# One conditioned attention layer on one core: the last tile's weighting shared by three engines, the alpha product put first in the projection, and the last two tiles reordered

## The chip, the cores and the metric

One core of a Trainium2 chip. The metric is device time in microseconds of one execution; the medians below are over separate runs, and the profile is one more execution, recorded by the hardware profiler. Engines: TensorE (PE, its weight loads PEld), VectorE (DVE), ScalarE (ACT), GpSimd (POOL) and SyncE (SP, which issues DMAs).

## The reference

Input `x` is (2, 1024, 256), 2048 tokens; there are 16 heads of 64. Each token attends to four keys: one made from a conditioning vector of its batch, and those of its left neighbour, itself and its right neighbour.

```
q = x @ WQ + bq ; k = x @ WK + bk ; ak = ax @ WK + bk ; av = ax @ WV + bv
K = [ak, k[l-1], k[l], k[l+1]] ;  V = [av, k[l-1], k[l], k[l+1]]
alphas = softmax(q . K / 8)          # four numbers per token and head
att = sum_j alphas[j] * V[j]         # 1024 numbers per token
out = x + att @ WO + bo
```

All is in float32. The neighbour rows serve as keys and as values.

## The kernel before, in words

The tokens are cut into 16 tiles (NT) of 128; a tile fills the 128 partitions. Matrix products use split operands: each factor is a high part plus the rest (`hi`, `lo`), and `three` (L585 to L588) issues hi*hi, lo*hi and hi*lo. The keys of a tile lie in `keys` in three copies: shifted down, in place, shifted up; the shifted ones come by SP's DMAs.

For each tile t:

- TensorE makes keys (`key`) and queries (`query` 0, 1, 2, in three column blocks). Before a query block starts, ScalarE writes the bias into its bank (`seed_q`, L319); the query waits for that.
- VectorE multiplies query and keys (`multiply`, L463), sums per head (L506), takes the softmax (L516 to L534) and writes `alpha`: 48 weights of the neighbours, 16 of the conditioning row.
- GpSimd multiplies 34 of the 48 head blocks of the keys by their alpha (L275) and adds the three shifts (L278, L282). ScalarE does the other 14 heads, one by one (`weigh`, L333, in pieces of 4, 4 and 6).
- TensorE transposes `alpha` (L726); ScalarE copies it out (`alpha_t`, L386). TensorE transposes the weighted sum in two halves (`turn` 0 and 1, L683); ScalarE copies the high part out (`high`, L344), VectorE the rest (`low`, L469).
- TensorE multiplies by WO in two halves (`project` 0 and 1, 12 products each), on a bank in which ScalarE has first put `x` (`seed`, L424). The **alpha product** (L701, two float32 passes of 256 columns) adds the conditioning row and the biases: transposed alpha times a small matrix `m_ext`. ScalarE copies the bank to `y` (L405) and SP stores it.

The order is written out by hand, one list per engine, over an iteration i in which several tiles are under way. TensorE's list in iteration i: transpose of alpha of tile i-1; `query(i, 2)`; `turn(i-2, 0)`, `turn(i-2, 1)`; `project(i-3, 1)`, which ends with the alpha product; `query(i+1, 0)`; `key(i+3)`; `project(i-2, 0)`; `query(i+1, 1)`. ScalarE's: `seed_q(i, 2)`; copy of alpha of tile i-1; `keep_key(i+2, 1)`; four weightings of tile i-1; `high(i-2, 0)` and `(i-2, 1)`; `seed_q(i+1, 0)`; four weightings; `y` of tile i-3; six weightings; seed of the output bank of tile i-2; `seed_q(i+1, 1)`; exponentials; `keep_key(i+3, 0)`. Every engine works through its list in order. The output bank is one for all tiles but the last, which uses a query bank that is free by then.

The last tile (15) is weighted otherwise: VectorE takes the first two shifts in two halves of 8 heads (L567, then the adds L575 and L578), ScalarE all 16 heads of the third shift.

Of the kernel before, what the change touches and what calls it, by code (L numbers as in the profile page):

```python
# [7 lines left out]
ALU = mybir.AluOpType  # L8
# [4 lines left out]
def program(nc, x, xt, cols, wq, wqt, bq, wk, bk, wv, wo, bo, out):  # L13
    B, L, C = x.shape
    E = wq.shape[1]
    H, D = 16, 64
# [37 lines left out]
    with ExitStack() as ctx:  # L54
# [3 lines left out]
        def sem(name):  # L58
            return ctx.enter_context(nc.semaphore(name))
# [78 lines left out]
        s_seed, s_p2, s_y = sem("s_seed"), sem("s_p2"), sem("s_y")  # L138
        s_lastw, s_last01, s_lastatt = sem("s_lastw"), sem("s_last01"), sem("s_lastatt")

        def row(v):
            return v.rearrange("(a n) -> a n", a=1)
# [98 lines left out]
        def _(pool):  # L241
# [20 lines left out]
            for t in range(NT - 1):  # L262
# [21 lines left out]
                if t == 0:  # L284
                    pool.wait_ge(s_wohi, 1)
                    pool.tensor_tensor(wo_lo[:, :, :], wo_raw[:, :, :], wo_hi[:, :, :].bitcast(F32),
                                       ALU.subtract).then_inc(s_wolo, 1)

        @block.scalar
        def _(act):  # L290
            act.dma_start(xt_raw[:, 0, :, 0:GT // 2], xt_cols[:, :, 0:GT // 2]).then_inc(s_xt0, 16)
# [29 lines left out]
            def weigh(t, k0, k1):  # L321
                if not 0 <= t < NT:
                    return
                if t == NT - 1:
                    k0, k1 = k0 * H // ACT_HEADS, k1 * H // ACT_HEADS
                heads = range(SHIFTS * H - (H if t == NT - 1 else ACT_HEADS) + k0,
                              SHIFTS * H - (H if t == NT - 1 else ACT_HEADS) + k1)
                for k in heads:
                    if k == heads[0]:
                        act.wait_ge(s_alpha, t + 1)  # L330
                        after(act, s_att, t - 1)
                    c0 = k * D - 2 * E
                    ins = act.activation(weighted[:, t % 2, 2, c0:c0 + D], keys[:, t % RING, 2, c0:c0 + D],  # L333
                                         ACT.Copy, scale=alpha[:, t % 2, S0 + k:S0 + k + 1])
                    if t == NT - 1:
                        ins.then_inc(s_lastatt, 1)
                    elif k == SHIFTS * H - 1:
                        ins.then_inc(s_wact, 1)

            def high(t, n):  # L340
                act.wait_ge(s_at[n], t + 1)
# [34 lines left out]
            for i in range(NT + 3):  # L376
                if i < NT:
                    if i == 1:
                        act.wait_ge(s_abias, 1)
                    if i > 0:  # L380
                        seed_q(i, 2)
                if 0 <= i - 1 < NT:
                    t = i - 1
                    act.wait_ge(s_alt, t + 1)
                    after(act, s_p2, t - 2)
                    act.activation(alpha_t[:, t % 3, :], at_ps[1][0:ONE + 1, 0:P], ACT.Copy).then_inc(s_altsb, 1)  # L386
                if i + 2 < NT:
# [12 lines left out]
                if 0 <= i - 3 < NT:  # L400
                    t = i - 3
                    act.wait_ge(s_p2, t + 1)
                    if t >= 2:
                        act.wait_ge(s_out[t % 2], 16 * (t // 2))
                    act.activation(y[:, t % 2, :], out_bank(t)[:, 0:C], ACT.Copy).then_inc(s_y, 1)  # L405
                weigh(i - 1, 8, ACT_HEADS)
                if i % GROUP == 0 and 2 <= i // GROUP + 1 < NG:
                    high_x(i // GROUP + 1)
                if i == 2:
                    act.wait_ge(s_m, 1)  # L410
                    act.wait_ge(s_m0, 1)
                    for b in range(B):
                        act.activation(m_ext[0:H, b, :], out_ps[32 * b:32 * b + H, 0:C], ACT.Copy).then_inc(s_msb, 1)
                if 0 <= i - 2 < NT:
                    t = i - 2
                    act.wait_ge(s_x[(t // GROUP) % 2], 16 * (t // GROUP // 2 + 1))
                    if t == 0:
                        act.wait_ge(s_mone, B)
                        act.wait_ge(s_msb, B)
                    if t == NT - 1:  # L420
                        act.wait_ge(s_qk, NQ * NT)
                    else:
                        after(act, s_y, t)
                    act.activation(out_bank(t)[:, 0:C], x_raw[:, (t // GROUP) % 2, t % GROUP, :], ACT.Copy).then_inc(s_seed, 1)  # L424
                if i + 1 < NT:
                    seed_q(i + 1, 1)
                if i < NT:
                    act.wait_ge(s_below, i + 1)
                    act.activation(q_ps[2][:, PROBS:PROBS + NS], q_ps[2][:, BELOW:BELOW + NS], ACT.Exp,
                                   scale=SCALE).then_inc(s_exp, 1)  # L430
                if i + 3 < NT:
                    keep_key(i + 3, 0)

        @block.vector
        def _(dve):
# [128 lines left out]
            for n in range(2):  # L564
                heads = slice(n * H // 2, (n + 1) * H // 2)
                for s in range(2):
                    dve.tensor_tensor(weighted[:, t % 2, s, n * HALF:(n + 1) * HALF].rearrange("p (h d) -> p h d", d=D),  # L567
                                      keys[:, t % RING, s, n * HALF:(n + 1) * HALF].rearrange("p (h d) -> p h d", d=D),
                                      alpha[:, t % 2, S0 + s * H:S0 + (s + 1) * H][:, heads].unsqueeze(2)
                                      .broadcast_to([P, H // 2, D]), ALU.mult).then_inc(s_lastw, 1)  # L570
            low(NT - 2, 0)
            for n in range(2):
                now = weighted[:, t % 2, :, n * HALF:(n + 1) * HALF]
                dve.wait_ge(s_lastw, 2 * (n + 1))
                dve.tensor_tensor(now[:, 0, :], now[:, 0, :], now[:, 1, :], ALU.add).then_inc(s_last01, 1)  # L575
                dve.wait_ge(s_last01, n + 1)
                dve.wait_ge(s_lastatt, (n + 1) * H // 2)
                dve.tensor_tensor(now[:, 0, :], now[:, 0, :], now[:, 2, :], ALU.add).then_inc(s_att, 1)  # L578
            low(NT - 2, 1)
            low(NT - 1, 0)  # L580
            low(NT - 1, 1)

        @block.tensor
        def _(pe):
# [88 lines left out]
            def turn(t, n):  # L673
                if t < NT - 1:
                    pe.wait_ge(s_att, t + 1)
                else:
                    pe.wait_ge(s_att, NT + n)
                after(pe, s_lo[n], t)
                if n == 1:
                    pe.wait_ge(s_altsb, min(t + 2, NT))  # L680
# [3 lines left out]
                ins.then_inc(s_at[n], 1)  # L684

            def project(t, n):
                pe.wait_ge(s_lo[n], t + 1)
                if n == 0:
                    pe.wait_ge(s_seed, t + 1)
                    if t == 0:  # L690
                        pe.wait_ge(s_wolo, 1)
                for c in range(n * EC // 2, (n + 1) * EC // 2):
                    ins = three(out_bank(t)[:, 0:C], at_hi[:, t % 2, c, :], at_lo[:, t % 2, c, :],
                                wo_hi[:, c, :], wo_lo[:, c, :], False)
                ins.then_inc(s_o[n], 1)
                if n == 1:
                    pe.wait_ge(s_altsb, t + 1)
                    if t == 0:
                        pe.wait_ge(s_msb, B)
                        pe.wait_ge(s_mone, B)  # L700
                    pe.matmul(out_bank(t)[:, 0:C], alpha_t[:, t % 3, :], m_ext[:, t // TB, :],  # L701
                              start=False, stop=True, skip_group_check=True).then_inc(s_p2, 1)


            pe.wait_ge(s_zeros, 1)
# [10 lines left out]
            score_first()  # L716
            key(2)

            for i in range(NT + 3):
                if 0 <= i - 1 < NT:  # L720
                    t = i - 1
                    pe.wait_ge(s_alpha, t + 1)
# [6 lines left out]
                if i == 0:  # L729
                    pe.wait_ge(s_wv, 16)  # L730
                    cond_columns(wv_raw, s_av)
                if 0 <= i - 2 < NT:
                    turn(i - 2, 0)
                    turn(i - 2, 1)
                if 0 <= i - 3 < NT:
                    project(i - 3, 1)
                if i + 1 < NT:
                    query(i + 1, 0)
# [1 line left out]
                    key(i + 3)  # L740
                if i == 1:
                    make_m()
                if 0 <= i - 2 < NT:
                    project(i - 2, 0)
                if i + 1 < NT:
                    query(i + 1, 1)


# [29 lines left out]
```

## Time and profile before

| | |
|---|---|
| runs | 214.32, 215.55, 214.32 us; median 214.32 |
| profiled execution | 215.18 us; span 213.4 us, first to last instruction |
| mean granted TensorE clock | 0.944 of 2.4 GHz |
| busy share of the span | PE 90%, PEld 81%, DVE 78%, POOL 68%, ACT 63% |
| chain that ended last, by engine | PE 73%, DVE 13%, ACT 6%, DMA 3%, issue 3% |

The busy share is an average over stages with different limits: loading and set-up (to about 45 us), the middle, and the end, where no keys and queries are left to compute. A start time counts from the first instruction of the span. The chain is followed back from the last instruction to what released it, step by step; the row of a wait names the idle time ahead of the instruction and the engine and line that ended it.

### The profile page before, as it was taken

What the parts mean: (1) busy time and instruction counts of PE and PEld (TensorE: products, weight loads), DVE (VectorE), ACT (ScalarE), POOL (GpSimd) and SP (SyncE); (2) the same over time, 40 slices, a digit from 0 to 9 for tenths busy, and PEclk for the clock granted to TensorE, in tenths of its full rate; (3) what the DMA queues carried; (4) which work ended last, traced back from release to release, by engine and by line L of the source; (5) the groups of instructions that cost most, each with busy time, mean ns of one, the idle gap of its engine ahead of it and who ended that gap; (6) DMA issues with size and microseconds to landing.
All of it is one profiled execution on the core that took longest, in us unless ns stands there. A gap on an engine that the chain in (4) does not pass through costs nothing.

```text
span 213.4 us, 3564 instructions
## 1 busy us (share of the span) xinstructions
PE 192.2 (90%) x1157; PEld 173.6 (81%) x1157; DVE 165.6 (78%) x208; ACT 135.2 (63%) x419; POOL 144.9 (68%) x61
## 2 busy tenths in 40 slices
PE   7899919997979999999999999999999969777585
PEld 5599418986868989899998989898999969666474
DVE  0742281099589989999989899999989899999830
ACT  2650201717467859795969697786959596684830
POOL 1920200094899999899897979898987979996000
PEclk9976985759999999999999999999999999996999
DMA  6967199761546252852647170728345261000000
GB/s 175 406 206 202 41 270 336 230 204 34 167 122 174 65 156 74 247 146 81 187 133 197 30 221 21 204 57 255 102 132 143 80 182 43 25 0 26 28 18 31
DMA packets 15094, 29.09 MB, mean 136 GB/s; under 512 B 2690, under 2 KB 9347, under 8 KB 15076
## 3 DMA queue, kind: packets, MB, share of 16 engines
q1 hardware_dynamic: 14512, 28.06, 44.1%
q10 hardware_dynamic: 564, 0.81, 1.2%
q8 instruction: 9, 0.15, 0.3%
q14 instruction: 9, 0.07, 0.1%
HBM read 9.99 MB, written 2.10 MB: 57 GB/s over the span
## 4 chain that ended last, share of the span: by engine, by line
PE 73%; DVE 13%; ACT 6%; DMA 3%; issue 3%; DVEq 0%; ACTq 0%
PE bank L586 20%; PE bank L588 19%; PE bank L587 19%; DVE bank L506 6%; PE bank L683 5%; PE bank L637 4%; ACT weighted L333 3%; DVE qk L463 3%; PE bank L701 2%; DMA xt_raw<-in_xt 2%; DVE at_lo L469 2%; PE bank L669 2%; DVE qk L484 1%; PE bank L726 1%; ACT keys L311 1%
## 5 line engine op out<-in xcount | busy, mean ns | idle before, releaser
L275 POOL TENSOR_TENSOR weighted<-keys,alpha 128x2176 f32<-128x2176 f32 x15 | 59.5, 3969 | 20.7 <-DVE alpha L534 20.4
L333 ACT ACTIVATE weighted<-keys,alpha 128x64 f32<-128x64 f32 x226 | 58.8, 344 | 0.0
L463 DVE TENSOR_TENSOR qk<-bank,keys 128x1152 f32<-128x1152 f32 (+1 forms) x45 | 53.0, 1219 | 3.5 <-PE bank L588 3.0
L506 DVE TENSOR_REDUCE bank<-qk 128x48 f32<-128x3072 f32 x16 | 53.6, 3350 | 0.1
L282 POOL TENSOR_TENSOR weighted<-weighted 128x1024 f32<-128x1024 f32 x15 | 36.0, 2401 | 14.1 <-ACT weighted L333 13.8
L586 PE MATMUL bank<-wo_hi,at_hi 128*128 128x256 f32 x128 | 37.9, 296 | 8.5 <-ACT bank L424 8.5
L586 PE MATMUL bank<-wq_hi,xt_hi 128*128 128x384 f32 (+3 forms) x98 | 37.3, 381 | 7.2 <-DVE wq_lo L512 4.3
L278 POOL TENSOR_TENSOR weighted<-weighted 128x1024 f32<-128x1024 f32 x15 | 37.0, 2464 | 1.2
L587 PE MATMUL bank<-wo_hi,at_lo 128*128 128x256 f32 x128 | 36.0, 282 | 0.0
L588 PE MATMUL bank<-wo_lo,at_hi 128*128 128x256 f32 x128 | 36.0, 281 | 0.0
L586 PEld LDWEIGHTS bank<-wo_hi,at_hi 128*128 128x128 f32 x128 | 24.2, 189 | 11.0 <-issue 10.6
L587 PE MATMUL bank<-wq_hi,xt_lo 128*128 128x384 f32 (+3 forms) x98 | 33.1, 338 | 0.0
L588 PE MATMUL bank<-wq_lo,xt_hi 128*128 128x384 f32 (+3 forms) x98 | 33.1, 338 | 0.0
L311 ACT ACTIVATE keys<-bank 128x512 f32<-128x512 f32 x32 | 18.9, 593 | 15.0 <-PE bank L588 15.0
L319 ACT ACTIVATE bank<-bias 128x384 f32<-128x384 f32 (+2 forms) x48 | 22.0, 463 | 8.6 <-DVE alpha L534 8.6
L586 PEld LDWEIGHTS bank<-wq_hi,xt_hi 128*128 128x128 f32 x98 | 19.8, 202 | 9.0 <-DVE wq_lo L512 4.4
L586 PE MATMUL bank<-wk_hi,xt_hi 128*128 128x512 f32 x60 | 25.4, 423 | 0.0
L587 PE MATMUL bank<-wk_hi,xt_lo 128*128 128x512 f32 x60 | 25.0, 416 | 0.0
L588 PE MATMUL bank<-wk_lo,xt_hi 128*128 128x512 f32 x60 | 24.9, 415 | 0.0
L587 PEld LDWEIGHTS bank<-wo_hi,at_lo 128*128 128x128 f32 x128 | 24.4, 190 | 0.4
L588 PEld LDWEIGHTS bank<-wo_lo,at_hi 128*128 128x128 f32 x128 | 24.4, 190 | 0.0
L469 DVE TENSOR_TENSOR at_lo<-bank,at_hi 128x512 fp32r<-128x512 f32 x32 | 21.7, 682 | 2.6 <-ACT at_hi L344 1.8
(82 smaller groups left out, 282.0 us busy)
## 6 DMA issues: line engine op xcount, KB each, us to landing
keys<-keys SPq DMA_DIRECT2D x32, 448.0 KB, 4.4
x_raw<-in_x SPq DMA_DIRECT2D x4, 512.0 KB, 4.1
out<-y SPq DMA_DIRECT2D x16, 128.0 KB, 2.5
keys<-keys SPq DMA_DIRECT2D x32, 60.0 KB, 4.1
xt_raw<-in_xt SPq DMA_DIRECT2D x3, 512.0 KB, 4.4
keys<-in_wqt SPq DMA_DIRECT2D x1, 1028.0 KB, 11.3
weighted<-in_wk SPq DMA_DIRECT2D x2, 512.0 KB, 4.9
weighted<-in_wq SPq DMA_DIRECT2D x2, 512.0 KB, 8.0
```

What stands on the lines that cost most here:

```text
L275: pool.tensor_tensor(now.rearrange("p (h d) -> p h d", d=D), of.rearrange("p (h d) -> p h d", d=D), a, ALU.mult).then_inc(s_wm, 1)
L278: pool.tensor_tensor(weighted[:, t % 2, 0, :], weighted[:, t % 2, 0, :], weighted[:, t % 2, 1, :], ALU.add).then_inc(s_w01, 1)
L282: pool.tensor_tensor(weighted[:, t % 2, 0, :], weighted[:, t % 2, 0, :], weighted[:, t % 2, 2, :], ALU.add).then_inc(s_att, 1)
L311: act.activation(keys[:, j % RING, CENTRE, n * HALF:(n + 1) * HALF], k_ps[n][:, :], ACT.Copy).then_inc(s_ksb, 1)
L319: act.activation(q_ps[n][:, 0:c1 - c0], bias[:, c0:c1], ACT.Copy).then_inc(s_qbias, 1)
L333: ins = act.activation(weighted[:, t % 2, 2, c0:c0 + D], keys[:, t % RING, 2, c0:c0 + D], ACT.Copy, scale=alpha[:, t % 2, S0 + k:S0 + k + 1])
L463: dve.tensor_tensor(qk[:, :, c0:c1], q, keys[:, t % RING, :, c0:c1], ALU.mult).then_inc(s_qk, 1)
L469: dve.tensor_tensor(at_lo[:, t % 2, half, :], at_ps[n][:, :].rearrange("p (k t) -> p k t", t=P), at_hi[:, t % 2, half, :].bitcast(F32), AL ...
L506: dve.tensor_reduce(s[:, 1:, :], qk[:, :, :].rearrange("p s (h d) -> p s h d", d=D), AX_X, ALU.add).then_inc(s_score, 1)
L586: pe.matmul(out_ap, hi, w_hi, start=first, stop=False, skip_group_check=True)
L587: pe.matmul(out_ap, lo, w_hi, start=False, stop=False, skip_group_check=True)
L588: return pe.matmul(out_ap, hi, w_lo, start=False, stop=last, skip_group_check=True)
```

## The change

Three edits. (1) The last tile: VectorE weights all three shifts of heads 0 to 7 and then of heads 8 and 9 (`weight_last`); GpSimd weights two shifts of heads 10 to 15 and adds; ScalarE weights the third shift of these six heads, all in one piece, ahead of `high` of tile 14. (2) The alpha product moves from the end of `project(t, 1)` to the front of `project(t, 0)`, for every tile; `y` then waits for `s_o[1]` (the last product of `project(t, 1)`) in place of `s_p2`. (3) TensorE's end: both halves of `project(13)` come before the transpose of alpha of tile 15; then `turn(14)`, `turn(15, 0)`, `project(14, 0)`, `turn(15, 1)`, `project(14, 1)`, `project(15)`. ScalarE seeds the banks of tiles 14 and 15 one behind the other.

```diff
+    DHEADS = 10
...
@@ gpsimd, behind its loop
+            t = NT - 1
...
+            pool.wait_ge(s_alpha, NT)
...
+            pool.tensor_tensor(now, of, a.unsqueeze(3).broadcast_to([P, 2, H - DHEADS, D]), ALU.mult).then_inc(s_endm, 1)
...
+            pool.tensor_tensor(now[:, 0, :], now[:, 0, :], now[:, 1, :], ALU.add).then_inc(s_end01, 1)
...
+            pool.wait_ge(s_endact, 1)
+            pool.tensor_tensor(now[:, 0, :], now[:, 0, :], now[:, 2, :], ALU.add).then_inc(s_endatt, 1)
@@ scalar, weigh(t, k0, k1)
                 if t == NT - 1:
-                    k0, k1 = k0 * H // ACT_HEADS, k1 * H // ACT_HEADS
+                    if k0 > 0:
+                        return
+                    heads = range(2 * H + DHEADS, SHIFTS * H)
@@ scalar, the loop
-                    after(act, s_p2, t - 2)
+                    after(act, s_o[1], t - 2)
...
-                    act.wait_ge(s_p2, t + 1)
+                    act.wait_ge(s_o[1], t + 1)
...
-                if 0 <= i - 2 < NT:
-                    t = i - 2
+                for t in (i - 2,) if 0 <= i - 2 < NT - 2 else (NT - 2, NT - 1) if i == NT else ():
@@ vector, behind its loop
+            weight_last(0, 0, H // 2)
+            low(NT - 2, 0)
             low(NT - 2, 1)
+            weight_last(1, H // 2, DHEADS)
             low(NT - 1, 0)
             low(NT - 1, 1)
@@ tensor, turn(NT - 1, n)
-                    pe.wait_ge(s_att, NT + n)
+                    pe.wait_ge(s_lastatt, n + 1)
+                    if n == 1:
+                        pe.wait_ge(s_endatt, 1)
@@ tensor, project(t, n)
                 if n == 0:
                     pe.wait_ge(s_seed, t + 1)
+                    pe.wait_ge(s_altsb, t + 1)
...
                     pe.matmul(out_bank(t)[:, 0:C], alpha_t[:, t % 3, :], m_ext[:, t // TB, :],
-                              start=False, stop=True, skip_group_check=True).then_inc(s_p2, 1)
+                              start=False, stop=False, skip_group_check=True)
+                pe.wait_ge(s_lo[n], t + 1)
@@ tensor, the loop
-            for i in range(NT + 3):
+            for i in range(NT + 1):
...
-                if 0 <= i - 3 < NT:
+                if 0 <= i - 3 < NT - 3:
                     project(i - 3, 1)
...
-                if 0 <= i - 2 < NT:
+                if 0 <= i - 2 < NT - 2:
                     project(i - 2, 0)
+                if i - 2 == NT - 3:
+                    project(NT - 3, 1)
...
+            turn(NT - 1, 0)
+            project(NT - 2, 0)
+            turn(NT - 1, 1)
+            project(NT - 2, 1)
+            project(NT - 1, 0)
+            project(NT - 1, 1)
```

`weight_last(n, h0, h1)` is one product over three shifts and the heads h0 to h1, and two adds, each waiting for the instruction before it.

## Rows read from the trace of the kernel before

**Rows 1.** Windows: bounds, length, busy (count) of PE, PEld, DVE, ACT, POOL, PEclk.

```profile
100.00:110.00 10.00, 10.00 (x67) 9.37 (x67) 9.22 (x12) 7.63 (x26) 9.05 (x4) 1.00 0.58 172
```

**Rows 2.** Timeline (start, length, engine, line, [idle before]): transposes 2, 11, 12.

```profile
69.94 0.27 PE L726 MATMUL bank<-ident,alpha 128*128 128x128 f32 x1
...
159.30 0.27 PE L726 MATMUL bank<-ident,alpha 128*128 128x128 f32 x1
...
159.61 0.27 ACT L386 ACTIVATE alpha_t<-bank 65x128 f32<-65x128 f32 x1 [1.43 <-PE bank L726]
...
160.26 1.06 ACT L333 ACTIVATE weighted<-keys,alpha 128x64 f32<-128x64 f32 x4
...
161.22 1.06 ACT L344 ACTIVATE at_hi<-bank 128x512 fp32r<-128x512 f32 x2
...
162.17 0.49 ACT L319 ACTIVATE bank<-bias 128x384 f32<-128x384 f32 x1
...
162.49 0.60 PE L701 MATMUL bank<-m_ext,alpha_t 65*128 65x256 f32 x2
...
169.22 0.27 PE L726 MATMUL bank<-ident,alpha 128*128 128x128 f32 x1
```

**Rows 3.** Timeline, the one wait of a query for its bias seed.

```profile
62.99 0.49 ACT L319 ACTIVATE bank<-bias 128x384 f32<-128x384 f32 x1
...
63.53 0.19 PEld L586 LDWEIGHTS bank<-wq_hi,xt_hi 128*128 128x128 f32 x1 [1.71 <-ACT bank L319]
63.53 0.44 PE L586 MATMUL bank<-wq_hi,xt_hi 128*128 128x384 f32 x1 [1.48 <-ACT bank L319]
...
63.81 0.34 PE L587 MATMUL bank<-wq_hi,xt_lo 128*128 128x384 f32 x1
...
63.99 0.34 PE L588 MATMUL bank<-wq_lo,xt_hi 128*128 128x384 f32 x1
```

**Rows 4.** The chain of waits: start, us, what.

```profile
162.65 0.44 PE bank L701 x2
...
169.38 0.12 PE bank L726
```

**Rows 5.** Timeline of VectorE, products of tile 14 and last alpha.

```profile
177.46 3.48 DVE L463 TENSOR_TENSOR qk<-bank,keys 128x1152 f32<-128x1152 f32 x3
...
195.47 0.22 DVE L534 TENSOR_TENSOR alpha<-bank,inv 128x64 f32<-128x64 f32 x1
```

**Rows 6.** Timeline, a seed of the output bank and two projections behind one.

```profile
192.69 0.37 ACT L424 ACTIVATE bank<-x_raw 128x256 f32<-128x256 f32 x1
...
193.21 0.36 PE L586 MATMUL bank<-wo_hi,at_hi 128*128 128x256 f32 x1 [2.26 <-ACT bank L424]
...
202.09 0.36 PE L586 MATMUL bank<-wo_hi,at_hi 128*128 128x256 f32 x1 [2.50 <-ACT bank L424]
```

**Rows 7.** Windows, the stretch with the lower clock (the 0.50 is PEclk).

```profile
194.00:197.25 3.25, 2.93 (x15) 2.64 (x14) 3.11 (x9) 1.19 (x6) 1.41 (x1) 0.50 0.00 0
```

**Rows 8.** Timeline of the tail, before: weighting, turns, last copy.

```profile
195.73 2.50 DVE L567 TENSOR_TENSOR weighted<-keys,alpha 128x512 f32<-128x512 f32 x4
...
199.51 0.69 DVE L578 TENSOR_TENSOR weighted<-weighted 128x512 f32<-128x512 f32 x1
...
203.58 1.03 PE L683 MATMUL bank<-ident,weighted 128*128 128x128 f32 x8
...
210.83 0.38 ACT L405 ACTIVATE y<-bank 128x256 f32<-128x256 f32 x1 [3.66 <-PE bank L701]
```

**Rows 9.** Timeline of VectorE and GpSimd, the weighting with and without company.

```profile
88.38 1.21 DVE L490 TENSOR_TENSOR xt_lo<-xt_raw,xt_hi 128x1024 fp32r<-128x1024 f32 x1
...
88.54 4.76 POOL L275 TENSOR_TENSOR weighted<-keys,alpha 128x2176 f32<-128x2176 f32 x1
...
98.72 3.85 POOL L275 TENSOR_TENSOR weighted<-keys,alpha 128x2176 f32<-128x2176 f32 x1 [0.30 <-DVE alpha L534]
...
193.03 2.38 POOL L282 TENSOR_TENSOR weighted<-weighted 128x1024 f32<-128x1024 f32 x1
```

More of the change, by code:

```diff
@@ L287, in _ @@
                                        ALU.subtract).then_inc(s_wolo, 1)
+            t = NT - 1
+            now, of = (v[:, slot, 0:2, DHEADS * D:].rearrange("p s (h d) -> p s h d", d=D)
+                       for v, slot in ((weighted, t % 2), (keys, t % RING)))
+            a = alpha[:, t % 2, S0:S0 + 2 * H].rearrange("p (s h) -> p s h", h=H)[:, :, DHEADS:]
+            pool.wait_ge(s_alpha, NT)
+            pool.wait_ge(s_at[0], t - 1)
+            pool.wait_ge(s_at[1], t - 1)
+            pool.tensor_tensor(now, of, a.unsqueeze(3).broadcast_to([P, 2, H - DHEADS, D]), ALU.mult).then_inc(s_endm, 1)
+            now = weighted[:, t % 2, :, DHEADS * D:]
+            pool.wait_ge(s_endm, 1)
+            pool.tensor_tensor(now[:, 0, :], now[:, 0, :], now[:, 1, :], ALU.add).then_inc(s_end01, 1)
+            pool.wait_ge(s_end01, 1)
+            pool.wait_ge(s_endact, 1)
+            pool.tensor_tensor(now[:, 0, :], now[:, 0, :], now[:, 2, :], ALU.add).then_inc(s_endatt, 1)
         @block.scalar
@@ L324, in weigh @@
                 if t == NT - 1:
[L325 to L327 removed]
+                    if k0 > 0:
+                        return
+                    heads = range(2 * H + DHEADS, SHIFTS * H)
+                else:
+                    heads = range(POOL_HEADS + k0, POOL_HEADS + k1)
                 for k in heads:
@@ L563, in _, with weight_last @@
             dve.wait_ge(s_at[1], t - 1)
[L564 to L574, printed above, removed]
+            def weight_last(n, h0, h1):
+                now, of = (v[:, slot, :, h0 * D:h1 * D].rearrange("p s (h d) -> p s h d", d=D)
+                           for v, slot in ((weighted, t % 2), (keys, t % RING)))
+                a = alpha[:, t % 2, S0:S0 + SHIFTS * H].rearrange("p (s h) -> p s h", h=H)[:, :, h0:h1]
+                dve.tensor_tensor(now, of, a.unsqueeze(3).broadcast_to([P, SHIFTS, h1 - h0, D]), ALU.mult).then_inc(s_lastw, 1)
+                now = weighted[:, t % 2, :, h0 * D:h1 * D]
+                dve.wait_ge(s_lastw, n + 1)
                 dve.tensor_tensor(now[:, 0, :], now[:, 0, :], now[:, 1, :], ALU.add).then_inc(s_last01, 1)
                 dve.wait_ge(s_last01, n + 1)
-                dve.wait_ge(s_lastatt, (n + 1) * H // 2)
-                dve.tensor_tensor(now[:, 0, :], now[:, 0, :], now[:, 2, :], ALU.add).then_inc(s_att, 1)
+                dve.tensor_tensor(now[:, 0, :], now[:, 0, :], now[:, 2, :], ALU.add).then_inc(s_lastatt, 1)
+            weight_last(0, 0, H // 2)
+            low(NT - 2, 0)
             low(NT - 2, 1)
+            weight_last(1, H // 2, DHEADS)
             low(NT - 1, 0)
@@ L686, in project @@
             def project(t, n):
-                pe.wait_ge(s_lo[n], t + 1)
                 if n == 0:
                     pe.wait_ge(s_seed, t + 1)
[L690 to L696, printed above, removed]
                     pe.wait_ge(s_altsb, t + 1)
@@ L700, in project @@
                         pe.wait_ge(s_mone, B)
+                        pe.wait_ge(s_wolo, 1)
                     pe.matmul(out_bank(t)[:, 0:C], alpha_t[:, t % 3, :], m_ext[:, t // TB, :],
-                              start=False, stop=True, skip_group_check=True).then_inc(s_p2, 1)
+                              start=False, stop=False, skip_group_check=True)
+                pe.wait_ge(s_lo[n], t + 1)
+                for c in range(n * EC // 2, (n + 1) * EC // 2):
+                    ins = three(out_bank(t)[:, 0:C], at_hi[:, t % 2, c, :], at_lo[:, t % 2, c, :],
+                                wo_hi[:, c, :], wo_lo[:, c, :], False, c == EC - 1)
+                ins.then_inc(s_o[n], 1)
             pe.wait_ge(s_zeros, 1)
```

11 lines of the change are left out of this document (5 added, 6 removed).

## The prediction

> **What bounds the kernel now.** First the windows of the middle: from 100 to 110 us TensorE is busy for 10.00 of 10.00 us at full clock, VectorE 9.22, GpSimd 9.05, ScalarE 7.63 [rows 1]. A pipelined engine can look busy and still wait, so I read one tile of the timeline next [rows 2], and the chain of waits, which from 70 us on runs over TensorE alone until 169.38 [rows 4]. Call the transpose of tile t's weights `T(t)` (L726). It starts at 69.94 for tile 2 and at 169.22 for tile 12: ten tiles in 99.28 us, 9.93 each. So there is no slack in the middle: whatever is put between two `T` moves everything behind it. From `T(12)` on no keys are left to compute and VectorE takes over: its three products of tile 14 run back to back, 3.48 us from 177.46, and the last alpha starts at 195.47 and ends 0.22 later, at 195.69 [rows 5]. Behind that lies the tail: TensorE waits for seeds of the output bank, which stand in ScalarE's queue behind its share of the last weighting [rows 6], and the last copy to `y` starts at 210.83 [rows 8].
>
> The change edits the tail, but "alpha product first" edits all sixteen tiles. I cost the middle first.
>
> **Middle, part 1: an alpha product comes forward.** The pair of L701 takes 0.44 us on the chain [rows 4]. Tile 0's product now runs in `project(0, 0)`, behind TensorE's last idle of the start (63.53, [rows 3]) and ahead of `T(2)`; before, it ran behind `T(2)`. In a stretch without slack the eleventh product ahead of `T(12)` costs its full length: +0.43.
>
> **Middle, part 2: a cover goes.** This is the largest term. Before, the order behind the two turns is `project(i-3, 1)`, alpha product, `query(i+1, 0)`. That query waits for a bias seed which ScalarE writes at the end of a chain that starts with `T` itself: copy of alpha, keys, four weightings, two `at_hi`, seed, without idle, from 159.61 to 162.17 + 0.49 = 162.66 [rows 2]. TensorE is through with the projection at 162.49, where L701 starts, so the alpha product covers the seed, to 162.49 + 0.44 = 162.93. Moved away, it leaves TensorE at the query at 162.49 with the seed 0.17 off. What a wait for this seed costs shows once, at the start [rows 3]: seed done at 63.48, first product at 63.53, and the second 0.28 behind it where the next spacing is 0.18. So 0.17 + 0.05 + 0.10 = 0.32 per tile. Nothing gives it back, as ScalarE's chain hangs on `T` and moves with it. Below, the price is 0.17 + 0.05 = 0.22, if the restart were hidden. I take 0.32, from the same wait of the same query. Ten tiles, from `T(2)` to `T(12)`, pay it: +3.2, at the least +2.2.
>
> On the restart: the weight load of the waiting product starts at 63.53 together with the product [rows 3], so nothing was loaded ahead. The Trainium skill ("TensorE: Matmul & The Clock Gate", Step-by-step: what each phase is for) says that TensorE pulls weight loads ahead of running matmuls. By that rule the price would be 0.22 and the sum 1.0 us lower; the row does not show it for a load behind a wait.
>
> So `T(12)`, and VectorE's chain behind it, come 0.43 + 3.2 = 3.6 us later. The stalls of TensorE for seeds in tiles 13 to 15 lie beside VectorE's chain; only one delay may reach it. `query(14, 1)` ends up to 0.43 later, while VectorE has no idle between its products [rows 5]: between 0 and 0.43, I take 0.24, nearer the upper end less the little that the data waited.
>
> **Tail.** Times here stay on the clock of the trace of before, with the 3.6 left out. Alpha of tile 15 is there at 195.69 + 0.24 = 195.93.
> TensorE: the seed of tile 13 ends at 193.06 before [rows 6]. ScalarE follows `T(14)`, which now lies behind an alpha product more in each of tiles 13 and 14: 0 to 0.9 later, I take 0.4. The product starts 0.14 after its seed, at 193.6. Twelve products behind a wait take 203.58 - 202.09 = 1.49 [rows 6, 8], 0.117 each and 0.08 to start. Now both halves of tile 13 and the alpha product stand ahead of `T(15)`: 0.08 + 0.43 + 24 x 0.117 = 3.3, thus `T(15)` at 196.9 at full clock. But here the granted clock matters: after the idle of 2.26 us ahead of 193.21, 194.00 to 197.25 ran at 0.50, the 1.2 GHz level [rows 6, 7]. The idle here is some 2.6 us. If the clock falls again for as long, 1.6 us of work is lost, and `T(15)` starts at 198.5. After the idle of 2.50 us ahead of 202.09 [rows 6] the products kept their full spacing, so it can go either way.
> ScalarE, from `T(15)`: alpha copy at +0.31; six weightings at 0.265 (1.06 for four) to +2.05; two `at_hi` (1.06) to +3.0 [rows 2]; `y` and two seeds at 0.35 each to +3.35, +3.6 and +3.95 [rows 6, 8]. The two halves of tile 13 have thus moved in front of ScalarE's whole tail.
> VectorE: 3 x 512 elements at 0.61 per 512, less two starts, is 1.7; two adds at 0.69 [rows 8], each behind the one before it: first half at 199.2, hidden. Then `low` of tile 14 behind `at_hi` (+2.5), the second `low`, and the two heads, done at +4.9.
> GpSimd: 768 elements at 3.85/2176 us and two adds of 384 at 2.38/1024 [rows 9] are 3.15 us, done at 199.2 if nothing disturbs it. It is disturbed: the same product took 4.76 instead of 3.85 beside one VectorE subtraction of 1.21 us [rows 9], three quarters of the overlap. With 3 us of VectorE's weighting beside it, it ends at about 202. The Trainium skill ("GPSIMD Engine Reference", 8. Key points) speaks of this against the change: GpSimd shares its SBUF interfaces with VectorE and contends with VectorE instructions that have two SBUF inputs. The trace agrees, at 0.91 us per 1.21. I let it cost nothing, as `turn(15, 1)` comes at `T(15)` + 5.7, 202.6 at the earliest; without that cover it costs 0.3.
> TensorE again: `project(14, 0)` starts at +3.6 + 0.14, after `turn(15, 0)`. Then alpha 0.43, products 1.49, `turn(15, 1)` 0.44 (half of 1.03, less the drain), 1.41, alpha 0.43, 2 x 1.41, and 0.2 to drain: 7.2 in all. `y` of tile 15 starts at `T(15)` + 11.0: 207.9 at full clock, 209.5 with one stretch at 1.2 GHz. Before: 210.83. So the tail gains 2.9 or 1.3, with 0.24 paid. The new waits hold up little: nothing stands behind GpSimd's third instruction, which waits for ScalarE's six heads (+2.05); `turn(15, 0)` waits at the head of TensorE's queue for `low(14, 0)` (+3.2), and `project(14, 0)` behind it waits longer for its seed anyway. At nothing I also cost `y` and the alpha ring waiting on `s_o[1]` (earlier than the old wait, and ScalarE's order keeps it behind the weightings), and SP's stores, which come one per `y` as before; 2.2 us still follow the last `y` to the end of the span.
>
> **Sum.** 0.43 + 3.2 - 1.3 = +2.3 with one such stretch. On the profiled execution (215.18, of it 213.4 span) that is 217.5; the median of the runs shown is 214.32, 0.86 lower, and on it I forecast **216.6 us**.
>
> **Rivals.**
> One, the clock stays at 2.4 GHz through the tail: +0.43 + 3.2 - 2.9 = +0.7, 215.0. For it: 202.09 ran at full spacing after 2.50 us idle. Against: 193.21 did not after 2.26.
> Two, the change does not do what it says and the tail is no shorter: a second stretch at 1.2 GHz on the products of tiles 14 and 15, after the idle of some 2 us behind `turn(14, 1)`: +1.6 more, 218.2.
> Three, the other side: TensorE's order alone decides and the uncovered seed costs nothing, as ScalarE reaches the seed 0.22 us earlier against `T` than now. Then 0.43 + 0 - 2.9 = -2.5, 211.8, or -0.9, 213.4, with the stretch. It decides at `query(i+1, 0)`: the seed must be done when the last product of `project(i-3, 1)` is issued. For it: the order of ScalarE has four weightings and two copies ahead of the seed, whose lengths could shift. Against: they run without idle and in the same spacing in the tile shown.
>
> **How the numbers follow.** About 1% (2.1 us) is what a measurement can tell here from no change. Chances: forecast 0.45, clock at full 0.25, two stretches 0.15, seed in time 0.15. The range takes in the forecast with the stall at its bounds (215.6 to 216.6), the full clock down to its cheap stall (214.0) and two stretches (218.2): 213.9 to 218.2; only the third rival is left out. Its half at 211.8 is faster by over 1%: 0.07. Slower by over 1% starts at 216.5: two stretches and somewhat over two thirds of the forecast, 0.47. The rest, 0.46, lies within.
>
> **What would show it.** Of the middle: tiles at 10.25 us from `T` to `T` instead of 9.93; the wait of the query for the bias seed near the top of the list of waits with ten times some 0.3; the eleven products of L701 ahead of `T(12)`; the last alpha at about 199.3. Of the tail: from the last alpha to the last `y` 12 to 13.6 us instead of 15.4; the six weightings of ScalarE behind both halves of tile 13; GpSimd's last product stretched to twice its length. Wrong it would be if tiles stay at 9.93 us, or if the tail keeps its 15 us.

## The result, and the profile after

Slower: the median after is 219.59 us (six runs, 218.20 to 220.71), and 215.49 for the kernel before, run beside it (six, 214.32 to 217.31). The medians differ by 4.1 us, and the ratio is 1.0214 [1.0174, 1.0255]. The profiled execution after took 218.20 us, the lowest of its six, with a span of 216.4; before it was 215.18 and 213.4. So the two traces account for 3.0 us of the 4.1. Medians here take in all runs and ratios leave disturbed runs out, so the two can differ by half a microsecond (e2: 1.9 us by the medians, 1.5 by the ratio), and the profiles of two experiments (e4, e7) are of disturbed runs, from which only the spacings and durations named there are read.

The functions moved down in the file: L339 is the query's bias seed, L482 VectorE's product of query and keys, L553 alpha, L588 to L593 and L301 to L307 the last weighting on VectorE and GpSimd, L605 to L607 TensorE's products, L704 the turns, L716 the alpha product, L746 `T`, L425 the copy to `y`.

The page after, the chain by engine (before, TensorE carried 73% of it and ScalarE 6%):

```profile
PE 54%; ACT 19%; DVE 8%; issue 7%; DMA 7%; SPq 3%; ACTq 0%; DVEq 0%
```

ScalarE has entered the chain. The list of waits of the middle, 70 to 170 us, says where (engine, line, what it waited for: us in all, times, longest):

```profile
PEld bank L605 <- ACT bank L339: 2.6, 10, 0.3
```

Ten times TensorE stands at `query(i+1, 0)` for the bias seed. One of them in the timeline after (start, length, engine, line, [idle before]), to be held against the place where L701 stood before [rows 2]:

```profile
165.03 0.49 ACT L339 ACTIVATE bank<-bias 128x384 f32<-128x384 f32 x1
...
165.24 0.27 PE L607 MATMUL bank<-wo_lo,at_hi 128*128 128x256 f32 x1
...
165.57 0.19 PEld L605 LDWEIGHTS bank<-wq_hi,xt_hi 128*128 128x128 f32 x1 [0.26 <-ACT bank L339]
165.57 0.44 PE L605 MATMUL bank<-wq_hi,xt_hi 128*128 128x384 f32 x1
...
165.85 0.34 PE L606 MATMUL bank<-wq_hi,xt_lo 128*128 128x384 f32 x1
```

The projection's last product starts at 165.24; the seed ends at 165.03 + 0.49 = 165.52, and the query starts at 165.57. Its load starts with it, and its second product comes 0.28 behind the first.

The span splits at four events that both traces have (T(t): the transpose of tile t's weights):

| stretch | before | after | difference | forecast |
|---|---|---|---|---|
| start to `T(1)` | 60.12 | 59.58 | -0.54 | 0 |
| `T(1)` to `T(2)` | 9.82 | 10.26 | +0.44 | +0.43 |
| `T(2)` to `T(12)` | 99.28 | 102.56 | +3.28 | +3.2 |
| `T(12)` to last alpha | 26.25 | 27.77 | +1.52 | +0.24 |
| last alpha to last `y` | 15.36 | 13.64 | -1.72 | -1.57 |
| behind it | 2.57 | 2.59 | +0.02 | 0 |

Tiles take 10.25 us. The term that missed is the fourth. Windows after (bounds, length, busy of PE, PEld, DVE, ACT, POOL, then PEclk, the granted clock), first the idle ahead of `project(12, 0)`, then the end of that half with `query(15, 1)`, then `project(13)`:

```profile
186.30:187.90 1.60, 0.13 (x1) 0.13 (x2) 1.60 (x1) 1.60 (x7) 1.24 (x2) 1.00 0.24 82
188.80:192.10 3.30, 3.30 (x15) 3.30 (x14) 2.28 (x5) 0.43 (x2) 3.30 (x2) 0.50 0.00 0
...
199.00:202.20 3.20, 3.20 (x17) 3.20 (x16) 3.08 (x6) 0.21 (x1) 2.82 (x2) 0.50 0.00 0
```

Behind `T(12)` two stretches lie at the 1.2 GHz level, where the trace of before has one, of 3.25 us, in the tail [rows 7]. In the first of the two the products of `query(15, 1)` are 0.32 apart (190.51, 190.83, 191.15) instead of the 0.175 they take at full clock, and VectorE, which multiplies them with the keys, runs dry. The timeline of VectorE:

```profile
189.79 1.36 DVE L482 TENSOR_TENSOR qk<-bank,keys 128x1152 f32<-128x1152 f32 x1
...
192.51 1.36 DVE L482 TENSOR_TENSOR qk<-bank,keys 128x1152 f32<-128x1152 f32 x1 [1.36 <-PE bank L607]
...
200.17 0.22 DVE L553 TENSOR_TENSOR alpha<-bank,inv 128x64 f32<-128x64 f32 x1
200.43 1.76 DVE L588 TENSOR_TENSOR weighted<-keys,alpha 128x1536 f32<-128x1536 f32 x1
202.22 1.85 DVE L591 TENSOR_TENSOR weighted<-weighted 128x512 f32<-128x512 f32 x1
204.10 1.37 DVE L593 TENSOR_TENSOR weighted<-weighted 128x512 f32<-128x512 f32 x1
```

It waits 1.36 us behind the first product of tile 15. Before, the three products of tile 15 ran without a gap, as those of tile 14 did [rows 5]:

```profile
186.55 3.49 DVE L463 TENSOR_TENSOR qk<-bank,keys 128x1152 f32<-128x1152 f32 x3
```

So of the 1.52 us, 0.06 came between the alphas of tiles 13 and 14 (9.16 instead of 9.10) and 1.46 between those of tiles 14 and 15 (10.55 instead of 9.09). In the tail VectorE's rows show something that I had put on one side only: an add of 512 elements takes 1.85 and 1.37 us where it took 0.69 [rows 8]. GpSimd beside it:

```profile
200.47 3.05 POOL L301 TENSOR_TENSOR weighted<-keys,alpha 128x768 f32<-128x768 f32 x1 [0.38 <-DVE alpha L553]
203.60 1.32 POOL L304 TENSOR_TENSOR weighted<-weighted 128x384 f32<-128x384 f32 x1
205.00 1.33 POOL L307 TENSOR_TENSOR weighted<-weighted 128x384 f32<-128x384 f32 x1
```

### The profile page after: what moved, and what is told of

Same layout as the page of the kernel before. It is cut to its first block, busy times and chain, and to the rows that moved or that the text cites. A ratio compares the mean times of both kernels' runs of the same rounds, so it can differ in the third digit from the quotient of the medians.

```text
span 216.4 us, 3554 instructions
## 1 busy us (share of the span) xinstructions
PE 192.9 (89%) x1157; PEld 173.5 (80%) x1157; DVE 167.0 (77%) x206; ACT 132.6 (61%) x409; POOL 150.3 (69%) x64
## 4 chain that ended last, share of the span: by engine, by line
PE 54%; ACT 19%; DVE 8%; issue 7%; DMA 7%; SPq 3%; ACTq 0%; DVEq 0%
PE bank L605 17%; PE bank L606 15%; PE bank L607 15%; ACT weighted L355 8%; DMA weighted<-in_wq 4%; PE bank L716 3%; ACT at_hi L364 3%; DVE bank L525 3%; ACT keys L331 3%; ACT bank L339 3%; DMA xt_raw<-in_xt 2%; PE bank L688 2%; DVE qk L503 1%; DVE at_lo L488 1%; DVE qk L482 1%
## 5 line engine op out<-in xcount | busy, mean ns | idle before, releaser
L482 DVE TENSOR_TENSOR qk<-bank,keys 128x1152 f32<-128x1152 f32 (+1 forms) x45 | 53.3, 1219 | 7.9 <-PE bank L607 7.4
L355 ACT ACTIVATE weighted<-keys,alpha 128x64 f32<-128x64 f32 x216 | 56.3, 345 | 0.0
L605 PE MATMUL bank<-wq_hi,xt_hi 128*128 128x384 f32 (+3 forms) x98 | 36.3, 370 | 9.8 <-DVE wq_lo L531 6.0
L605 PE MATMUL bank<-wo_hi,at_hi 128*128 128x256 f32 x128 | 41.1, 321 | 0.0
L606 PE MATMUL bank<-wo_hi,at_lo 128*128 128x256 f32 x128 | 36.9, 288 | 0.0
L607 PE MATMUL bank<-wo_lo,at_hi 128*128 128x256 f32 x128 | 36.9, 288 | 0.0
L607 PE MATMUL bank<-wq_lo,xt_hi 128*128 128x384 f32 (+3 forms) x98 | 33.0, 337 | 0.0
L605 PEld LDWEIGHTS bank<-wq_hi,xt_hi 128*128 128x128 f32 x98 | 19.7, 201 | 13.3 <-ACT bank L339 6.6
L339 ACT ACTIVATE bank<-bias 128x384 f32<-128x384 f32 (+2 forms) x48 | 22.0, 464 | 8.6 <-DVE alpha L553 8.6
L606 PEld LDWEIGHTS bank<-wo_hi,at_lo 128*128 128x128 f32 x128 | 25.2, 197 | 0.4
L605 PEld LDWEIGHTS bank<-wo_hi,at_hi 128*128 128x128 f32 x128 | 25.2, 197 | 0.4
L607 PEld LDWEIGHTS bank<-wo_lo,at_hi 128*128 128x128 f32 x128 | 25.3, 198 | 0.0
L605 PE MATMUL bank<-wk_hi,xt_hi 128*128 128x512 f32 x60 | 25.0, 417 | 0.0
L607 PE MATMUL bank<-wk_lo,xt_hi 128*128 128x512 f32 x60 | 24.7, 412 | 0.0
```

The source lines that it names most:

```text
L339: act.activation(q_ps[n][:, 0:c1 - c0], bias[:, c0:c1], ACT.Copy).then_inc(s_qbias, 1)
L482: dve.tensor_tensor(qk[:, :, c0:c1], q, keys[:, t % RING, :, c0:c1], ALU.mult).then_inc(s_qk, 1)
L605: pe.matmul(out_ap, hi, w_hi, start=first, stop=False, skip_group_check=True)
L606: pe.matmul(out_ap, lo, w_hi, start=False, stop=False, skip_group_check=True)
L607: return pe.matmul(out_ap, hi, w_lo, start=False, stop=last, skip_group_check=True)
```

## The experiments

**Theory.** (A) The old alpha product covered ScalarE's bias seed; moved, it leaves the query waiting 0.32 us in each of ten tiles. (B, rival) The product's place within the projection itself costs the time (its wait, the accumulation), whatever the seed does. (C, rival) The edits at the end cost it: their instructions, their order, or the sharing. For the 1.5 us in tile 15: a stretch at 1.2 GHz, against the late query as such.

**e1, the alpha product's move alone, in the kernel before.**

```
+                if n == 0:            # project(t, n), behind the wait for the output bank's seed
+                    ... alpha product, start=False, stop=False
                 pe.wait_ge(s_lo[n], t + 1)
                 ... twelve products
-                if n == 1:
-                    ... alpha product, stop=True, .then_inc(s_p2, 1)
```

> The kernel before with one edit of the three: the alpha product first in the projection, in every tile; the last tile and the order of the end are as before. Theory A (the alpha product covered ScalarE's bias seed, and the query now waits for it): transposes of alpha 10.25 us apart in the middle instead of 9.93, ten waits of the weight load in front of the query of some 0.26 us, and about +3.4 us in all (ten times 0.32, a product more ahead of the last key tile, and up to 0.4 back at the end). Rival B (the float32 pair costs more in front of the projection than behind it, with no wait): also 10.25 us here, but no waits for the seed. Rival C (the loss comes from the edits of the end): 9.93 us and no loss.

222.2 us, 1.0332 [1.0282, 1.0382]: +6.7 by the medians, twice the 3.4 expected. The wait of the middle came back whole (same view as after):

```profile
PEld bank L586 <- ACT bank L319: 2.6, 10, 0.3
```

`T(2)` to `T(12)` took 102.63, tiles 10.25. So the 3.3 us of the middle need nothing of the end's edits, and C falls for them. The other three came where the old order of the end meets the late tiles: the last two alphas are 10.54 apart, and from the last alpha to the last `y` it is 18.05 instead of 15.36, with the granted clock at 0.50 from 189.6 to 193.0, 199.8 to 203.2 and 206.6 to 213.4. In this profiled execution, the slowest of its six, that is 1.5 us more than before from `T(12)` to the last alpha and 2.7 more behind it; which low stretch costs how much was not taken apart.

**e2, the end alone: after, with the alpha product last again in tiles 0 to 13.**

```
+                first = t >= NT - 2
-                    ... alpha product ahead of the twelve
+                    if first: alpha_product(False)
                 ... twelve products
+                if n == 1 and not first:
+                    ins = alpha_product(True)
```

> The changed kernel with the alpha product back at the end of the projection in tiles 0 to 13 (first only in tiles 14 and 15, which the new order of the end needs). Theory A: 9.93 us per tile, no waits of the query for the bias seed, and what is left is the end: from the last alpha to the last y about 13.6 us instead of 15.4, thus 1.0 to 1.8 us faster than before, less what a stretch at 1.2 GHz in tiles 14 and 15 takes (up to 1.5). Rival B: the same 9.93. Rival C: slower than before by 2 us or more.

213.52 us, 0.9929 [0.9898, 0.996]: faster than before by 1.9 us (medians; 1.5 by the ratio), and 6.1 faster than after. Tiles 9.92, no wait for L339 in the list, alphas 9.09 apart, last alpha to last `y` 13.63. Its profile has one low stretch, over `project(13)`, and none over `query(15, 1)`: that VectorE ran dry in after hangs on the middle's edit, not on the end's.

**e3 and e4, the seed earlier on ScalarE: in after (e3) and in before (e4).** It moves ahead of the four weightings and the two `at_hi` copies; in e3 the alpha product stays first.

```
+                if i + 1 < NT:
+                    seed_q(i + 1, 0)
                 weigh(i - 1, 0, 4)
 ...
-                if i + 1 < NT:
-                    seed_q(i + 1, 0)
```

> The changed kernel with one move on ScalarE: the bias seed of query block 0 ahead of the first four weightings, so that it is written some 1.5 us earlier against the transpose; the alpha product stays first. Theory A: the waits of the query vanish and the tiles are back at 9.93 us; against the changed kernel 2.5 to 3.3 us are won (at_hi comes 0.4 us later, which VectorE feels once, behind the last key tile). Rival B: 10.25 us as in the changed kernel, and no gain.

> The kernel before with the same move of the bias seed alone: the control of the run before. Theory A: the seed was covered, so 9.93 us per tile as it was, and 0 to 0.5 us slower (at_hi later). If ScalarE's order were worth something by itself, it would be faster than before by as much as the changed kernel gains from it.

e3: 216.64, 1.0044 [1.0003, 1.0084], 3 us under after (medians); `T(2)` to `T(12)` 100.09. The query's wait is gone, though the alpha product still stands first: this is A against B, and B falls for the eight tiles that are back at 9.93. Two of the ten take 10.31. In these two the alpha product itself, now at the front, waits for the seed of the output bank (in after the same two waits are 0.24 us each):

```profile
PEld bank L716 <- ACT bank L443: 1.1, 2, 0.5
```

Behind `T(12)` the trace of e3 is no shorter than that of after: 27.99 to the last alpha and 15.25 from there to the last `y`, with the clock at 0.50 from 177.5 to 181.0 and 204.8 to 208.2.

e4: 216.16, 1.0037 [0.9995, 1.0079], tiles 9.93. In the kernel before, whose alpha product covers the seed, the earlier seed buys nothing.

**e5 and e6, no idle TensorE late in the kernel: in after (e5) and in e2 (e6).** Unread products of 512 columns into a bank that is free by then: six, four and eight ahead of `project(11..13, 0)`, six ahead of `turn(15, 0)`. They are work added, for the clock alone.

```
+            def keep_busy(times):
+                ...
+                for _ in range(times):
+                    pe.matmul(k_ps[0][:, :], part(xt_hi, NT - 1)(0), wk_hi[:, 0, 0:HALF], start=True, stop=True)
```

> The changed kernel with products that nothing reads, on a key bank that is free by then, put where TensorE sits idle: 6, 4 and 8 of 512 columns ahead of the projections of tiles 11, 12 and 13, and 6 ahead of the first turn of tile 15. Theory A (in tiles 14 and 15 the uncovered loss is the clock, which falls to 1.2 GHz after the idle stretches, delays query (15, 1), and with it VectorE by 1.36 us, and later the transpose of the last alpha): the granted clock stays at 1.0 from tile 13 on, the wait of VectorE falls to 0.3 or less, the last two alphas stand 9.1 to 9.4 us apart instead of 10.55, and some 2 to 3 us are won against the changed kernel; the tiles of the middle stay at 10.25. Rival D (the wait of VectorE comes from the order and the longer work of TensorE alone): the two last alphas stay 10.5 apart and the time is that of the changed kernel or more.

> The end alone (alpha product last in tiles 0 to 13, first in 14 and 15) with the same products in the idle stretches. Theory A: no stretch at 1.2 GHz, so both halves of tile 13 are through when the last alpha comes, its transpose stands 0.3 us behind it instead of 2.4, and from the last alpha to the last y it takes 11.5 to 12.5 us instead of 13.6: 1 to 2 us faster than the end alone, about 3 us faster than before. Rival D: the same time as the end alone, or slower by the added products.

e5: 218.02, 1.0115 [1.0066, 1.0165], 1.6 under after (medians), less than the 2 to 3 expected. Windows of e5 (columns as above):

```profile
168.00:185.00 17.00, 16.69 (x109) 15.15 (x108) 15.76 (x21) 12.01 (x42) 13.79 (x6) 1.00 0.42 123
185.00:192.00 7.00, 6.33 (x42) 5.75 (x42) 6.86 (x10) 5.05 (x18) 6.58 (x4) 1.00 0.05 19
192.00:200.00 8.00, 7.62 (x54) 6.78 (x53) 7.86 (x10) 5.44 (x20) 7.84 (x3) 1.00 0.06 18
200.00:214.00 14.00, 11.41 (x86) 10.32 (x85) 8.74 (x11) 5.55 (x16) 5.71 (x4) 1.00 0.06 19
```

The clock stays at 1.00, the 2.4 GHz level, and VectorE's timeline has the three products of tile 15 in one piece again:

```profile
191.08 3.49 DVE L482 TENSOR_TENSOR qk<-bank,keys 128x1152 f32<-128x1152 f32 x3
...
200.00 0.22 DVE L553 TENSOR_TENSOR alpha<-bank,inv 128x64 f32<-128x64 f32 x1
...
202.05 1.85 DVE L591 TENSOR_TENSOR weighted<-weighted 128x512 f32<-128x512 f32 x1
203.94 1.37 DVE L593 TENSOR_TENSOR weighted<-weighted 128x512 f32<-128x512 f32 x1
```

The last alphas are 9.09 apart instead of 10.55, with the tiles still at 10.25 and `query(15, 0)` as late as in after, 4.5 us behind the start of the alpha of tile 13: the 1.5 us of tile 15 was the clock. The tail did not gain. `T(15)` starts 0.9 us behind the end of the last alpha instead of 2.4, yet from the last alpha to the last `y` it is 13.66: VectorE's first half ends at 203.94 + 1.37 = 205.31, 5.1 us behind alpha's end, `low` of tile 14 stands behind it on VectorE, and `turn(15, 0)` waits for that until 206.05. e6: 213.56, 0.9918 [0.9885, 0.9952], no gain over e2, for the same reason (13.65 from alpha to `y`, where 11.5 to 12.5 was expected); `T(15)` came 1.3 us behind alpha's end there and not 0.3, as `project(13, 0)` still starts late, behind its seed. In e2 and after, the late `T(15)` had hidden what the sharing costs VectorE.

**e7, GpSimd's share of the last tile behind VectorE's first half, in e2.**

```
+            pool.wait_ge(s_lastatt, 1)
```

> The end alone, with GpSimd's share of the last weighting started only when VectorE is through with its first half. Theory A (the two engines hold each other up when both read two operands of SBUF): VectorE's adds of 512 take 0.68 us each instead of 1.85 and 1.37, GpSimd's product of 768 takes 1.4 instead of 3.04, and GpSimd ends no more than 1.5 us later than it does now; the time moves by less than 1 us. Rival E (VectorE's long adds come from the dependence on the product ahead of them): they stay at 1.85 and 1.37.

213.65, 0.9909 [0.9871, 0.9947]: as e2, where `T(15)` is the bound. What it settles is the durations: VectorE's adds of 512 elements take 0.69 us each in it, so their dependence on the product ahead is not what stretched them. GpSimd's timeline of e7:

```profile
199.57 1.48 POOL L302 TENSOR_TENSOR weighted<-keys,alpha 128x768 f32<-128x768 f32 x1 [3.66 <-DVE weighted L594]
201.12 1.00 POOL L305 TENSOR_TENSOR weighted<-weighted 128x384 f32<-128x384 f32 x1
```

1.48 and 1.00 with no VectorE instruction on two SBUF operands beside them, where after has 3.05 and 1.32. With these the rows of after add up as turns taken: GpSimd's product at 200.47 stands until VectorE's ends at 200.43 + 1.76 = 202.19, which is 1.72, and 1.72 + 1.48 is 3.20, measured 3.05. VectorE's add at 202.22 stands until GpSimd's product ends at 203.52, and 1.30 + 0.69 is 1.99, measured 1.85. GpSimd's last add at 205.00 stands until 205.47, and 0.47 + 1.00 is 1.47, measured 1.33. Each time the one that came second waits for the end of the other, less 0.14 or 0.15. The Trainium skill ("SBUF — State Buffer", Who interferes with whom) says that a VectorE instruction with two SBUF inputs contends with a GpSimd instruction that reads SBUF, that the ports which the two share are an exclusive lock, and that the order of issue decides which of them is blocked. The trace agrees, to 0.15 us.

**e8 and e9, the end's two parts apart: e2's order with the weighting of before (e8), and the new weighting alone in the kernel before (e9).** The lines of e9:

```
+            pool.tensor_tensor(now, of, ... heads 10 to 15 of shifts 0 and 1 ..., ALU.mult).then_inc(s_endm, 1)
+            ... two adds, the second behind ScalarE's six heads (s_endact)
 ...
+            weight_last(0, 0, H // 2)
             low(NT - 2, 0)
+            weight_last(1, H // 2, DHEADS)
```

e8 is e2 with these lines as they were before.

> The new order of the end alone: alpha product last in tiles 0 to 13, and the last tile weighted as before, by VectorE in two halves and by ScalarE in 16 heads. If the sharing is worth something here: slower than the end alone by 0.5 to 2 us, as ScalarE has ten heads more (2.6 us) ahead of and between at_hi and the seeds. If the gain is all in the order: the same time as the end alone within 0.5 us.

> The kernel before with the new weighting of the last tile alone: VectorE 10 heads, GpSimd and ScalarE 6; the alpha product last and the order of the end as before. With the order alone at +2.1 us and both at -1.9, the sharing alone should be worth 0.5 to 2 us if the gain is ScalarE's ten weightings fewer ahead of at_hi and the seeds; if sharing and order are worth something only together, it is within 0.5 us of before or slower, as VectorE and GpSimd hold each other up (1.85 and 1.37 us for adds of 0.68).

e8: 217.46, 1.0111 [1.0067, 1.0154], alpha to `y` 17.30. e9: 215.0, 0.9977 [0.9939, 1.0015], alpha to `y` 14.71. So e8 is slower than before by 2.4 us (by the ratio), both edits together are faster by 1.5 (e2), and the sharing alone gives nothing that the times can tell, though its trace has 0.65 us less from alpha to `y`. In e8 `T(15)` stands behind both halves of tile 13 and the alpha product, and starts at 197.85, 2.3 us behind the last alpha's end (195.54); in e9 it starts at 195.62, 0.1 behind it (195.55). The order spends 2.2 us ahead of `T(15)`, to take work away from behind it. Only with the shorter weighting did that pay here, but e8 is not the order alone. From alpha to `y` it has 3.7 us more than e2, where 0.5 to 2 was expected. Of that, 2.0 lie between `T(15)` and the start of `project(14, 0)` (5.95 us against 3.92), where ScalarE's ten weightings more stand ahead of the seeds. Another 1.7 are the clock. Here are the starts of `project(14, 0)`, with its alpha product, and of `turn(15, 1)` behind it in e8:

```profile
203.80 1.15 PE L696 MATMUL bank<-m_ext,alpha_t 65*128 65x256 f32 x2 [0.99 <-ACT bank L426]
...
207.31 0.61 PE L686 MATMUL bank<-ident,weighted 128*128 128x128 f32 x4
```

They are 3.51 us apart, with the granted clock at 0.50 from 203.9 to 207.3; in e2, at full clock, they are 1.84 apart. What the order costs by itself without this second low stretch, no run shows.

**e10 and e11, the two bounds of the tail taken away together: in e2 (e10) and in after (e11).** Both have the unread products and GpSimd behind VectorE's first half; e10 also has `T(15)` in the middle of `project(13, 1)`.

```
+            pool.wait_ge(s_lastatt, 1)
 ...
+                    if t == NT - 3 and c == 3 * EC // 4:    # e10 only
+                        turn_alpha(NT - 1)
```

> The end alone (alpha product last in tiles 0 to 13) with three things put right: products that nothing reads in TensorE's idle stretches, GpSimd's share started behind VectorE's first half, and the transpose of the last alpha in the middle of the second projection half of tile 13. Theory A (what held the end back are the clock, the two engines' contention, and the transpose behind the whole of tile 13): transpose 0.3 us behind the last alpha, VectorE's first half through 3.2 us behind alpha instead of 5.2, and 11.5 to 12 us from the last alpha to the last y instead of 13.6: about 211.5 to 212, 1.6% below before. If the end is bound elsewhere (ScalarE's seeds behind at_hi), no faster than the end alone, 213.5.

> The changed kernel with the products in the idle stretches and GpSimd's share behind VectorE's first half: the run with the products alone kept 13.7 us from the last alpha to the last y though the transpose came 1.5 us earlier against alpha. Theory A (there VectorE's first half, held up by GpSimd, took over as what the first turn of tile 15 waits for): 12.2 to 12.8 us from the last alpha to the last y, and 0.9 to 1.5 us faster than with the products alone, about 216.8. Rival E: the same 13.7.

e10: 212.27, 0.9874 [0.9826, 0.9921], the fastest of all: 2.7 us under before by the ratio. Against e2 the intervals still overlap a little. From alpha to `y` it took 12.97, more than the expectation gives. VectorE's and GpSimd's timelines of e10 show what is left:

```profile
198.21 0.69 DVE L592 TENSOR_TENSOR weighted<-weighted 128x512 f32<-128x512 f32 x1
198.93 0.69 DVE L594 TENSOR_TENSOR weighted<-weighted 128x512 f32<-128x512 f32 x1
...
201.69 0.98 DVE L592 TENSOR_TENSOR weighted<-weighted 128x128 f32<-128x128 f32 x1
202.71 1.03 DVE L594 TENSOR_TENSOR weighted<-weighted 128x128 f32<-128x128 f32 x1
```

```profile
199.76 1.48 POOL L302 TENSOR_TENSOR weighted<-keys,alpha 128x768 f32<-128x768 f32 x1 [3.62 <-DVE weighted L594]
201.32 1.20 POOL L305 TENSOR_TENSOR weighted<-weighted 128x384 f32<-128x384 f32 x1
202.60 0.99 POOL L308 TENSOR_TENSOR weighted<-weighted 128x384 f32<-128x384 f32 x1
```

The first half is undisturbed, done 3.2 us behind alpha's end; the second half now pays, its adds of 128 elements at 0.98 and 1.03 instead of 0.29 (e7), and `turn(15, 1)` at 203.79 waits for both engines. e11: 216.01, 1.0048 [1.0014, 1.0082], alpha to `y` 12.98, alphas 9.10 apart, tiles 10.25. With GpSimd behind VectorE's first half it has 0.7 us less from alpha to `y` than e5, so in e5 the tail did hang on that half; 12.2 to 12.8 was expected. With the whole end mended, after is still 3.7 us above e10, and the table's two rows of the middle are 0.44 + 3.28 = 3.72. That closes the account of the alpha product's move.

## Why the prediction was wrong

The middle held; the time, 216.6 in a range of 213.9 to 218.2, did not. By its steps:

- **An alpha product comes forward**, 0.43: measured 0.44.
- **A cover goes**, 0.32 in ten tiles: measured 3.28 in ten. Its three parts are in the row of after: the seed ends 0.16 behind the place where the query could have started (165.24 + 0.12), the start 0.05 behind the seed, the restart 0.10 (0.28 less the usual 0.18). That the load starts with the product, and the restart is therefore paid, held. By the rule of the Trainium skill named there ("TensorE: Matmul & The Clock Gate", Step-by-step: what each phase is for), by which weight loads are pulled ahead of running products, ten tiles would have cost an estimated 2.2; behind a wait the rows do not show it. The third rival, in which the seed is in time, fell: e1 and e3 show the seed to be the cause, and the place in the projection to be free in eight tiles of ten.
- **One delay may reach VectorE, 0 to 0.43, I take 0.24**: this is the step that failed. It measured 1.52. The mechanism taken, one alpha product ahead of `query(14, 1)`, brought 0.06 at tile 14; what reached VectorE was a stretch at 1.2 GHz over `query(15, 1)`, 1.46 at tile 15. I had weighed that clock for the tail alone, from 194 us on, and not for the query's products which VectorE still needed. e5 shows it: clock held, 1.5 us back. The second rival had the right count of low stretches, two, and nearly the right size, but put the second behind `turn(14, 1)`.
- **Tail, -1.3 with 0.24 in it, so -1.57 from alpha on**: measured -1.72. `T(15)` was to come 2.6 behind alpha's end with one low stretch and came 2.4 behind (202.80, alpha's end 200.39); from there to `y` 11.0, measured 11.01. That the sum came out is in part luck, as `T(15)` was late enough to hide an error in it: I charged the sharing to GpSimd alone (it was to end 6.1 behind alpha and did so at 5.9), while VectorE's first half took 5.1 us instead of 3.3. e5 takes the cover away: `T(15)` 0.9 behind alpha's end, and 12.5 us from there to `y`. The row from which I took three quarters of the overlap held more than that: VectorE's subtraction overlaps GpSimd's product from 88.54 to 88.38 + 1.21 = 89.59 [rows 9], 1.05 us, and 1.05 + 3.85 less 0.14 is the 4.76 measured, the whole overlap and not three quarters.
- **The base.** I set the forecast on the median of three runs, 214.32. Six runs have 215.49, and the 23 to 29 beside each set of experiments 215.3 to 215.5. So 1.2 us of the miss of 3.0 lay in the base; the profiled execution's 215.18 was the better guide. Another 0.7 is the sum (3.0 against 2.3). The last 1.1 is that the profiled execution of after lies 1.4 under its own median, and that of before 0.3 under: what the other five runs of after lost is in no trace. e5, with the clock held, takes 1.6 from the median of after, but only 0.2 from its profiled execution. More time at 1.2 GHz can be a part of it: three of the five have a mean granted clock of 0.929 to 0.937 against 0.944 in the profiled one. The other two have 0.945 and are still 1.4 and 2.0 us longer, so it is not the whole, and the cause stays open.

## What to carry to other kernels

Before moving an instruction out of a stream without gaps, ask which other engine's write ends while it runs: the 0.44 us of the alpha product were not only work but the cover of a seed, and the move cost 0.32 us in every tile although the work stayed the same. Where a forecast weighs a stretch at the lower clock, put it on each consumer in turn, also on the one that is ahead of the tail. An engine given a share of another's work on SBUF data is to be costed on both sides, and an order that makes one engine late has to be timed together with the edit that shortens what follows: here it paid only so (e2 against e8), and part of that difference was the clock.

## What the runs showed of the hardware that I had not expected

VectorE with two operands in SBUF and GpSimd take turns by whole instructions, and either can be the one that stands: an add of 128 elements took 1.03 us instead of 0.29. VectorE's `low`, one operand of which lies in a bank that TensorE writes, is not held up: in e10 two of them, from 199.54, took their usual 1.28 us beside GpSimd's product of 1.48 from 199.76. The granted clock fell after an idle stretch of TensorE of 1.6 us in after (186.2 to 187.8), and neither after one of 1.65 us in the same trace (ahead of 178.8) nor after 2.5 us in before [rows 6]; unread products in such gaps kept it at 1.00 from 168 us to the end in e5, and in e6 they cost nothing that the medians show. The other way round, time won at full clock was worth nothing while another engine stood next in line (e6 against e2: 213.56 and 213.52).
